# Four input projections ahead of the table transposes, 11 instead of 18 blocks of products on GpSimd, and three extra matmuls ahead of the experts

## The diff under test

The fourth projection (group 1, imaginary part) moves from between the prefix matmuls to the start, in another PSUM bank. Sequence 6's products, both of scores and of values, go from GpSimd to VectorE, which makes its score products and sums ahead of `residual(0)`. ScalarE evacuates the second group's transposes before it normalises x1 of the first, and runs one expert's GELU more before `evac_l2(1)`. TensorE gets three matmuls whose result nobody reads, two ahead of `transpose_xh2(0)` and one behind it, and `transpose_xh2(1)` and `route(1)` come one expert later.

```diff
--- before.py
+++ after.py
@@ -206,12 +206,12 @@
             return a.unsqueeze(1).to_broadcast([P, HALF, P])
 
 
-        u_bank = [(bank[1][2], bank[1][3]), (bank[0][3], bank[1][3])]
+        u_bank = [(bank[1][2], bank[1][3]), (bank[0][2], bank[0][3])]
         table_bank = [bank[1][0], bank[1][1]]
         bo, bo2 = derived[:, 0:1], derived[:, 1:2]
         qkv_w, proj_w, router_w = attw[:, 0:QKV], attw[:, QKV:QKV + D], attw[:, QKV + D:]
-        POOL_S = [(0, 1), (4, 5, 6)]
-        DVE_S = [(2, 3), (7,)]
+        POOL_S = [(0, 1), (4, 5)]
+        DVE_S = [(2, 3), (7, 6)]
 
 
         def qk_product(g, s):
@@ -728,10 +728,10 @@
             values_sums(0)
             scores_products(1)
             scores_sums(1, 0)
+            scores_sums(1, 1)
             scores_pool_sum(1, 0)
+            residual(0)
             scores_pool_sum(1, 1)
-            residual(0)
-            scores_pool_sum(1, 2)
             scores_shift(1)
             softmax(1)
             top_logit(0)
@@ -876,8 +876,8 @@
             evac_ln(0)
             evac_qkv(0)
             normalise_xh(1)
+            evac_ln(1)
             normalise_x1(0)
-            evac_ln(1)
             exp_scores(0)
             evac_qkv(1)
             normalise_x1(1)
@@ -899,8 +899,8 @@
             weigh(0, 3)
             gelu_expert(0, 5)
             normalise_xh2(1)
+            gelu_expert(0, 6)
             evac_l2(1)
-            gelu_expert(0, 6)
             gelu_expert(0, 7)
             for e in range(NE):
                 gelu_expert(1, e)
@@ -915,8 +915,6 @@
             def project_in(q, part):
                 pe.wait_ge(win_loaded, 16)
                 pe.wait_ge(xT_loaded[q], 16)
-                if part and q:
-                    pe.wait_ge(rot_done, q)
                 t.matmul(u_bank[q][part], win[:, part, :], xT[:, q, :], start=True, stop=True).then_inc(u_ps, 1)
 
             def transpose_table(j):
@@ -941,7 +939,7 @@
 
 
             def mix_skip(q):
-                pe.wait_ge(rot_done, 1)
+                pe.wait_ge(rot_done, 2 - q)
                 pe.wait_ge(wrest_loaded, 16)
                 t.matmul(bank[q][2], win[:, 2, :], xT[:, q, :], start=True, stop=False)
 
@@ -957,7 +955,7 @@
 
             def mlp_in(q):
                 pe.wait_ge(outT_done, 2 * q + 1)
-                pe.wait_ge(rot_done, 2)
+                pe.wait_ge(rot_done, 2 - q)
                 t.matmul(bank[q][3], mixw[:, 2, :], outT[:, q, :], start=True, stop=True).then_inc(z_ps, 1)
 
 
@@ -1012,6 +1010,10 @@
                     last = t.matmul(bank[q][3][:, NE * m:NE * m + NE], l2T[:, q, cols(n)], router_w, start=True, stop=True)
                 last.then_inc(logit_ps, 1)
 
+
+            def keep_warm(n):
+                for _ in range(n):
+                    t.matmul(bank[0][0], idn, xT[:, 0, :], start=True, stop=True)
 
             def expert_in(q, e):
                 if e == 0:
@@ -1054,6 +1056,7 @@
             project_in(0, 0)
             project_in(0, 1)
             project_in(1, 0)
+            project_in(1, 1)
             pe.wait_ge(ident_ready, 1)
             transpose_table(0)
             transpose_table(1)
@@ -1061,8 +1064,6 @@
                 prefix(0, j)
                 if j + 2 < NCH:
                     transpose_table(j + 2)
-                if j == 4:
-                    project_in(1, 1)
             for j in range(NCH):
                 prefix(1, j)
             mix_skip(0)
@@ -1083,18 +1084,20 @@
             project_qkv(1)
             transpose_att(0)
             project_att(0)
+            keep_warm(2)
             transpose_xh2(0)
+            keep_warm(1)
             route(0)
             experts(0, 0, 3)
             transpose_att(1)
             expert_in(0, 4)
             project_att(1)
             expert_out(0, 3)
-            experts(0, 4, 5)
+            experts(0, 4, 6)
             transpose_xh2(1)
-            experts(0, 5, 6)
+            experts(0, 6, 7)
             route(1)
-            experts(0, 6, NE)
+            experts(0, 7, NE)
             experts(1, 0, NE)
```

## The computation

```python
# linear recurrence with a small mixer
u = einsum('btd,edh->ebth', x, W_in) + b_in            # 3 projections: real, imaginary, skip
h = scan(h * lam + gamma * (u[0] + 1j * u[1]))         # complex, over the 1024 steps
out = h.real @ W_mid[0] - h.imag @ W_mid[1] + b + u[2]
y = gelu(out @ w1 + w1_b) @ w2 + w2_b + out
x = layernorm(x + layernorm(y) * ln_g + ln_b)
# attention across the sequences of one step (16 heads of 8, 4 KV heads, causal)
probs = softmax(mask(q @ k.T / sqrt(8)))
h2 = x1 + (probs @ v) @ proj
# experts: top 2 of 8 by router logits
l2 = layernorm(h2) * w + b
z = h2 + sum_e gate[e] * (gelu(l2 @ w1[e]) @ w2[e])
out = layernorm(x + z)
```

## Baseline

| what | us |
|---|---|
| time, median of 3 runs (153.94 to 154.30) | 154.29 |
| profiled execution, its own time | 155.12 |
| its span on the slowest core (core 3); all cores 150.1 to 153.3 | 153.3 |
| busy of that span: PE / VectorE / ScalarE / GpSimd | 120.1 / 101.8 / 61.6 / 58.0 |
| mean granted TensorE clock, core 3; all cores 0.854 to 0.905 | 0.854 |
| share of the chain that ended last: PE / VectorE / ScalarE | 58% / 17% / 9% |
| PE idle before the second `transpose_xh2`, at 111.44 us, waiting for ScalarE | 0.55 |

### One profiled run, no edit

One profiled execution on the slowest core, in us unless ns is written; L12 is line 12 of the kernel. 1 busy time (PEld: TensorE's weight loads), 2 busy tenths in 40 slices (PEclk: granted clock), 3 DMA queues, 4 the chain that ended last, 5 costly groups with the idle time before them and its releaser, 6 DMA issues.

```text
span 153.3 us, 1835 instructions; the slowest of 8 cores (150.1 to 153.3 us)
## 1 busy us (share of the span) xinstructions
PE 120.1 (78%) x558; PEld 85.6 (56%) x558; DVE 101.8 (66%) x337; ACT 61.6 (40%) x135; POOL 58.0 (38%) x59
## 2 busy tenths in 40 slices
PE   0564999999999974737270499999999999999920
PEld 0312444444444634626150377999889889999920
DVE  2899990789989996768999779923223396003482
ACT  3015011910003148386511855556863157763300
POOL 6000006093000028280994099633755905440011
PEclk9996599999999999555555556999999999999995
DMA  4899999200000000000000000000000000200002
GB/s 69 211 309 312 336 345 325 124 0 0 0 0 4 0 0 2 0 0 0 2 0 0 0 0 4 0 0 0 2 4 0 0 2 4 68 0 0 0 0 68
DMA packets 4041, 8.41 MB, mean 55 GB/s; under 512 B 448, under 2 KB 1472, under 8 KB 3776
## 3 DMA queue, kind: packets, MB, share of 16 engines
q1 hardware_dynamic: 4032, 8.31, 17.6%
HBM read 7.78 MB, written 0.52 MB: 54 GB/s over the span
## 4 chain that ended last, share of the span: by engine, by line
PE 58%; DVE 17%; issue 9%; ACT 9%; POOL 2%; DMA 1%; POOLq 1%; DVEq 0%; ACTq 0%
PE sums L938 17%; PE rest L1040 12%; PE sums L1025 5%; PE rest L954 4%; PE sums L1026 4%; PE sums L1027 4%; DVE scores L574 3%; ACT xprev L804 2%; PE rest L991 2%; DVE prod L222 2%; PE rest L961 1%; DMA vecs<-vecs_dram 1%; DVE etmp L395 1%; DVE prod L232 1%; PE rest L978 1%
## 5 line engine op out<-in xcount | busy, mean ns | idle before, releaser
L1040 PEld LDWEIGHTS rest<-ew,xprev 128*128 128x128 f32 x240 | 29.0, 192 | 1.2
L1040 PE MATMUL rest<-ew,xprev 128*128 128x128 f32 x240 | 29.0, 275 | 0.0
L938 PE MATMUL sums<-xprev,tableT 128*128 128x512 f32 x56 | 27.3, 636 | 0.0
L288 POOL TENSOR_TENSOR rs<-var_eps,minus_half 128x4 f32<-128x4 f32 x10 | 10.1, 1011 | 43.3 <-DVE var_eps L539 43.3
L847 ACT ACTIVATE xprev<-sums 128x512 f32<-128x512 f32 x32 | 18.2, 608 | 12.2 <-PE sums L1027 11.8
L660 DVE SCALAR_TENSOR_TENSOR z<-rest,gates,z 128x128 f32<-128x128 f32 x28 | 8.0, 344 | 20.9 <-PE rest L1040 20.9
L938 PEld LDWEIGHTS sums<-xprev,tableT 128*128 128x128 f32 x56 | 11.2, 208 | 11.9 <-issue 11.9
L1025 PE MATMUL sums<-l_high,ew_low 128*128 128x512 f32 x32 | 14.9, 465 | 0.2 <-POOL l_low L320 0.2
L315 POOL TENSOR_TENSOR z<-z,post 128x512 f32<-128x512 f32 x8 | 10.1, 1269 | 10.5 <-ACT post L839 10.5
L1026 PE MATMUL sums<-l_low,ew_high 128*128 128x512 f32 x32 | 13.5, 422 | 0.0
L1027 PE MATMUL sums<-l_high,ew_high 128*128 128x512 f32 x32 | 13.4, 420 | 0.0
(11 more groups left out here) (163 smaller groups left out, 213.7 us busy)
## 6 DMA issues: line engine op xcount, KB each, us to landing
xprev<-xprev_dram SPq DMA_DIRECT2D x14, 256.0 KB, 9.2
ew<-ew_dram SPq DMA_DIRECT2D x2, 1024.0 KB, 14.8
xT<-xT_dram SPq DMA_DIRECT2D x2, 256.0 KB, 4.9
x_in<-x_dram SPq DMA_DIRECT2D x1, 512.0 KB, 10.4
out<-z SPq DMA_DIRECT2D x4, 128.0 KB, 1.8
mixw<-mixw_dram SPq DMA_DIRECT2D x1, 384.0 KB, 9.6
win<-win_dram SPq DMA_DIRECT2D x1, 192.0 KB, 8.6
attw<-attw_dram SPq DMA_DIRECT2D x1, 164.0 KB, 10.4
```

The lines of the kernel that those rows point to most:

```text
L288: g.tensor_tensor(rs[:, n, half(q)], var[:, half(q)], minus_half[:], ALU.pow).then_inc(rstd_sem, 1)
L938: last = t.matmul(bank[q][part], tableT[:, j, part, :], xprev[:, q, j, :], start=(j == 0), stop=(j == NCH - 1))
L1040: last = t.matmul(moe_bank(q, e, n)[:, cols(n)], hT[:, q, e % 2, f, cols(n)], ew2[:, e, f, :], start=(f == 0), stop=(f == NF - 1))
```

## Forecast, written ahead of the run

Bounds: TensorE's prefix run at the start, and the VectorE and ScalarE chain from scores to first expert. Start -1.6, attention +2.4 (1.0 and 1.4), fillers -1.3, second transposes -0.5: -1.0 us, so 153.3 us, range 151.0 to 155.6.

## Measured

The kernel now needs 1.3% more time.

The changed kernel took 156.33 us (median of 4 runs, 155.68 to 157.17) where the kernel before took 154.30: ratio 1.0129, 95% interval 1.0069 to 1.0189. It is slower, and the interval lies above 1. The profiled execution took 155.68 us and its slowest core's span is 153.9 us. All eight cores now end between 153.1 and 153.9 us, where before they lay between 150.1 and 153.3; the mean over the cores went from 151.60 to 153.46, up 1.86 us.

The account below looks back on a forecast made before the run.

Parts of the forecast that it names:

- the filling matmuls: Before the experts: run in idle time, raise the clock earlier, giving back up to 2.6 us of expert matmuls; counted 1.3 us.
- The early projection: At the start: leaving the prefix run gives about 0.9 us, a kept-up clock up to 2.8 us; counted 1.6 us gain.
- ScalarE's order: In attention: normalising x1(0) behind the second evacuation ends near 71.6, making the chain 1.0 us later.
- Sequence 6 on VectorE: Before the residual: its product (1.2 us) and sum (1.08) come in, sequence 5's sum (about 0.9) leaves; 1.4 us later.
- The prediction's own doubt: Before the experts: the later residual leaves some 3 us idle behind the first two fillers, so only 1.3 us counted.
- The second transposes one expert later: In the expert run: one expert's delay removes most of a 0.55 us wait; counted 0.5 us gain.
- a way to about 156 us: Slower case: clock falls before experts, third filler delays router 0.7 us, start gives only 0.9 us; slower's chance 0.25.

## Looking back

### Why the prediction was wrong

The prediction was 153.3 us, 1 us faster; the kernel is 2 us slower, 156.33 us. The main cause is sequence 6's products, which moved from GpSimd to VectorE: with them alone given back, the kernel took 152.93 us. The prediction's sum had five terms, and two of them failed, this one and the filling matmuls. Times below are means over the eight cores unless a core is named.

**The early projection: right, and larger.** It was put at 1.6 us, for a projection taken out of the prefix run and a clock that may stay up. The first transposes of attention's input (`transpose_xh(0)`) came 2.13 us earlier, and alone this part made the kernel 152.68 us (ratio to the kernel before 0.9865). The granted clock from 10 to 20 us is 1.00 on the slowest core of the changed kernel, where that of the kernel before had 0.66.

**ScalarE's order: right.** The exponential was to come 1.0 us later because normalising x1(0) now stands ahead of it. It came 1.11 us later against the step before it, and with the order put back about 1 us returned (95.08 us from the first `transpose_xh` to the end instead of 96.06).

**Sequence 6 on VectorE: the step that failed, and the main cause of the outcome.** The prediction scaled the score product from sequence 7's (seven eighths of 1.33 us, so 1.2 us), added its sum and took off sequence 5's, 1.4 us in all. Measured are 2.75 us up to the residual (6.69 us from the transposes of attention's output, `transpose_att(0)`, instead of 3.94), and with sequence 6 alone given back to GpSimd the residual was back at 3.94 us, the span fell by 3.74 us and the kernel took 152.93 us instead of 156.33 (ratio to the kernel before 0.9858 instead of 1.0129). Two things were missed.

First, the product took 2.69 us, not 1.2. The products on VectorE and GpSimd, both of them with two inputs in SBUF, take turns: with GpSimd held back until VectorE was through, the same product took 1.08 us and 1.61 us of the 2.75 returned. The 1.14 us that were left are less than the 1.4 us predicted, so the wait for GpSimd is what the sum lacked. The 1.33 us that were scaled held some such waiting too (sequence 7's product overlaps the end of a GpSimd product by 0.25 us), only far less. The Trainium skill's page "SBUF — State Buffer", section "Who interferes with whom", says that a VectorE instruction with two SBUF inputs contends with a GpSimd instruction that reads SBUF, and its section "Summary: rules for kernel authors" that the second one to issue then blocks until the first finishes. The trace agrees: 2.69 beside GpSimd's product, 1.08 without it, and GpSimd's own 2.78 against 1.81.

Second, the loss at the end is larger than the loss at the residual, 3.74 us against 2.79 between the changed kernel and the one with sequence 6 given back. The prediction had no term for this. The value product of sequence 6 also moved, and it stands ahead of the gates (the experts' weights) on VectorE: two value products of 2.46 and 3.12 us on core 0, where the kernel before had one of 2.94. With sequence 6 given back the gates were ready 4.46 us earlier (93.77 us instead of 98.23). On every core of the changed kernel the second group's `transpose_att(1)` starts 5.04 to 5.06 us after the gates, whether the clock rose to 1.00 by 90 us or only between 93 and 96; in the kernel before it is 5.05 or 5.06 us on six of the eight. This constant distance says that the gates set the time there; moving the gates alone was not tried. Core 7 of the changed kernel shows the waits, because there the clock came up early (1.00 from 90 us) and the first experts ran at full speed: VectorE's two value products, the gates, and ScalarE's and TensorE's waits (timeline).

```profile
89.84 5.74 DVE L232 TENSOR_TENSOR prod<-post,vx 128x1024 f32<-128x1024 f32 x2
...
97.99 0.19 DVE L656 TENSOR_TENSOR gates<-ranked,losers 128x32 f32<-128x32 f32 x1
...
98.27 1.14 ACT L839 ACTIVATE post<-rest,gates 128x128 f32<-128x128 f32 x4 [3.73 <-DVE gates L656]
...
99.96 0.50 PE L1027 MATMUL sums<-l_high,ew_low 128*128 128x512 f32 x1 [1.09 <-ACT xprev L847]
```

ScalarE waits 3.73 us for the gates, its next GELU comes late behind them, and TensorE waits 1.09 us for that; core 7's `transpose_att(1)` starts at 103.22 us, no earlier than on the cores with the low clock (103.02 to 103.84). With sequence 6 back on GpSimd the first expert matmul comes 2.92 us earlier and the first `expert_out`, which does not wait for the gates, 3.70. How much of that further 0.8 us is due to the clock and how much to other waits was not tried by itself.

**The filling matmuls: wrong, counted at 1.3 us and worth nothing.** They were to raise the clock before the first expert matmuls and so to shorten these. Without them the kernel took 156.57 us, the same within the intervals. The prediction's own doubt came true: on core 0 the granted clock was 1.00 from 82 to 84 us, while TensorE had nothing to do, and 0.50 again when the transposes came. The later residual widened that gap, to 4.8 us on core 0; with sequence 6 given back it was 3.0 us on that kernel's slowest core. There three of the eight cores (0, 1 and 5) had the clock at 1.00 from 86 us on, with the first expert matmuls, and still their `transpose_att(1)` started at 99.10 to 100.04 us, no earlier than on the other five (98.97 to 100.13): on these three, too, it came 5.05 us after the gates. So the premise that a clock raised earlier gives its time back is not borne out either: by that distance the gates set the time there. Whether the fillers pay in a kernel with both an early residual and earlier gates was not tried.

**The second transposes one expert later: right.** They were put at 0.5 us; from `transpose_att(1)` to the last matmul the changed kernel is 0.43 us shorter.

With the measured sizes the account is -2.13 + 1.11 + 2.75 - 0.43 = +1.30 us. Another 0.32 us was lost between the residual and `transpose_att(1)` and 0.24 behind the last matmul, which makes the 1.86 us of the spans; these two were not taken further.

The prediction named a way to about 156 us, with three reasons: the clock falls again before the experts, the third filler holds the router back, and the start gains less. The first came true. The router did start 0.64 us later, but without the fillers the time was the same, and the start gave more than was counted. Sequence 6 was not among the reasons, so it is luck that the named time comes near the measured one.

### What to carry to other kernels

Moving work between VectorE and GpSimd is no plain exchange where both have two inputs in SBUF: look at what the other engine runs at the same moment, and price the moved instruction as its own time plus the rest of the other's. Take nothing onto the engine whose next result everything waits for (here the residual), even where the engine that gives it up is the slower one, if that one's lateness was waited for by nobody. Work that only keeps the clock up has to end where the real work begins: two fillers followed by 4.8 us of waiting bought a full clock for the wait alone. And a faster clock gives back only what nothing else holds: here the experts waited for the gates.

### What the runs showed of the hardware

That the two engines' products alternate so strictly was not expected: three of the score products overlap on the timelines of the changed kernel, and each ends about its own undisturbed time after the one before it (GpSimd's 768 elements at 76.81 us, VectorE's 896 at 77.77, with 0.96 us between). VectorE's sums, which have one input, showed nothing of the kind: that of sequence 7 took 1.22 us beside a GpSimd product in the kernel before, and 1.22 us in the changed kernel, where GpSimd was idle by then. But one input is no safe sign: VectorE's copy of the top logits (L652, 8 columns) took 1.34 to 2.51 us on the cores of the kernel before, ending 0.03 us after an instruction of GpSimd on each, and 0.17 to 0.18 us in the changed kernel, where GpSimd was idle. This copy stands ahead of the gates too, so the changed kernel won back there most of what its second value product cost: from the residual to the gates it takes 18.16 us, where the kernel before took 17.67.
